# Splitting eleven items per tile instead of seven, with five differences taken by VectorE from PSUM

**Profiler page.** One profiled execution on the slowest core, in us unless ns is written; L12 is line 12 of the kernel. 1 busy time (PEld: TensorE's weight loads), 2 busy tenths in 40 slices (PEclk: granted clock), 3 DMA queues, 4 the chain that ended last, 5 costly groups with the idle time before them and its releaser, 6 DMA issues.

```text
span 1045.5 us, 11551 instructions
## 1 busy us (share of the span) xinstructions
PE 1007.8 (96%) x3261; PEld 590.5 (56%) x3261; DVE 771.7 (74%) x723; ACT 491.7 (47%) x630; POOL 813.8 (78%) x524
## 2 busy tenths in 40 slices
PE   3889999999999999999999999999999999999988
PEld 3744555555555555555555555555555555555555
DVE  4356787778787777777788777777788777777982
ACT  2153554544444554544444554454444555453443
POOL 6666889887989789887989789888989855556640
PEclk9899999999999999999999999999999999999999
DMA  8099998888998888888898888888897878779000
GB/s 160 8 203 219 204 201 180 180 182 178 198 200 174 189 176 183 181 181 179 193 203 171 192 177 184 181 180 181 190 204 167 198 176 181 177 179 218 16 1 1
DMA packets 42868, 176.27 MB, mean 169 GB/s; under 512 B 15522, under 2 KB 20130, under 8 KB 22372
## 3 DMA queue, kind: packets, MB, share of 16 engines
q1 hardware_dynamic: 34660, 173.96, 75.3%
q0 software_dynamic: 8192, 2.11, 1.9%
HBM read 172.89 MB, written 3.15 MB: 168 GB/s over the span
## 4 chain that ended last, share of the span: by engine, by line
PE 82%; DVE 5%; POOL 3%; DMA 3%; issue 2%; ACT 2%; SPq 2%; POOLq 0%; ACTq 0%; DVEq 0%
PE y L640 51%; PE y L648 17%; PE y L663 9%; POOL low L509 2%; PE xT L600 2%; DVE unsplit L1107 1%; PE xT L612 1%; DMA spread<-xcols 1%; DVE prod L1107 1%; POOL looked_up L499 1%; DMA looked_up<-in_tbl,ids_now 1%; SPq L431 1%; PE y L657 1%; DMA xcols<-xrows 1%; DVE z_kept_low L1184 0%
## 5 line engine op out<-in xcount | busy, mean ns | idle before, releaser
L509 POOL TENSOR_TENSOR low<-unsplit,high 128x1024 fp32r<-128x1024 f32 x221 | 525.1, 2389 | 120.9 <-ACT high L866 118.6
L640 PE MATMUL y<-prod,w1T 128*128 128x512 f32 x1024 | 477.8, 594 | 3.2 <-ACT kept L858 2.1
L1107 DVE TENSOR_TENSOR prod<-spread,h 128x1024 f32<-128x1024 f32 x288 | 349.6, 1216 | 122.4 <-PE y L640 105.4
L866 ACT CAST high<-unsplit 128x1024 fp32r<-128x1024 f32 x224 | 233.9, 1045 | 267.1 <-DVE unsplit L1107 266.9
L1107 DVE TENSOR_TENSOR unsplit<-spread,h 128x1024 f32<-128x1024 f32 x224 | 271.8, 1214 | 84.6 <-ACT h L852 84.6
L499 POOL DMA_INDIRECT looked_up<-in_tbl,ids_now x256 | 246.5, 963 | 66.1 <-issue 56.9
L640 PEld LDWEIGHTS y<-prod,w1T 128*128 128x128 f32 x1024 | 192.4, 190 | 162.5 <-issue 141.2
L648 PE MATMUL y<-high,w2T_high 128*128 128x512 f32 x448 | 226.7, 506 | 4.3 <-ACT high L866 4.3
L663 PE MATMUL y<-low,w2T_high 128*128 128x512 f32 x448 | 202.4, 533 | 2.3 <-POOL low L509 2.0
L648 PE MATMUL y<-high,w2T_low 128*128 128x512 f32 x448 | 177.5, 396 | 0.0
L852 ACT ACTIVATE h<-y,bias 64x512 f32<-64x512 f32 x128 | 83.3, 651 | 169.9 <-PE y L640 169.0
(11 more groups left out here) (117 smaller groups left out, 427.6 us busy)
## 6 DMA issues: line engine op xcount, KB each, us to landing
spread<-xcols SPq DMA_DIRECT2D x128, 1024.0 KB, 9.7
shifted<-xcols SPq DMA_DIRECT2D x120, 256.0 KB
looked_up<-in_tbl,ids_now POOLq DMA_INDIRECT x256
xcols<-xrows SPq DMA_DIRECT2D x32, 96.0 KB, 2.0
spread<-in_L_rec_W SPq DMA_DIRECT2D x3, 512.0 KB, 6.7
spread<-in_L_rec_W SPq DMA_DIRECT2D x1, 1024.0 KB, 11.2
wt<-in_W_top SPq DMA_DIRECT2D x2, 512.0 KB, 8.2
spread<-in_L_rec_W SPq DMA_DIRECT2D x2, 224.0 KB, 9.0
```

Of the source, the lines that this page charges most:

```text
L509: pool.tensor_tensor(low[kind][r][:, :, :], unsplit[kind][r][:, :, :], high[kind][r][:, :, :].bitcast(F32), ALU.subtract).then_inc(s_low[k ...
L640: last = pe.matmul(y[:, :], w, z[:, c, :], start=(n == 0 and c == 0), stop=(item in (LAST0, LAST1) and c == ITEM - 1))
L866: act.copy(high[kind][r][:, :, :], unsplit[kind][r][:, :, :]).then_inc(s_high[kind], 1)
L1107: dve.tensor_tensor(z, x[:, ITEM * n:ITEM * (n + 1), :], b[:, :].unsqueeze(1).to_broadcast([P, ITEM, COLS]), ALU.mult).then_inc(s_made[kin ...
```

**Starting point.**

| what | before |
|---|---|
| median of 3 runs | 1046.57 us |
| the profiled execution | 1047.29 us, span 1045.5 us |
| PE busy | 1007.8 us, 96% |
| DVE busy | 771.7 us, 74% |
| ACT busy | 491.7 us, 47% |
| POOL busy | 813.8 us, 78% |
| one ScalarE cast of a split item (x224) | 1045 ns |
| one GpSimd difference (x221) | 2389 ns |
| chain that ended last | PE 82%, DVE 5%, POOL 3%, DMA 3% |

**Computes.**

```python
e = jnp.stack([tbl_0[ids[:, 0]], ..., tbl_31[ids[:, 31]]], axis=1)      # (B, 32, 16)
x0 = h = e
for i in range(3):                                                       # W_i: (128, 32 * G)
    z = (x0[:, :, None, :] * h[:, None, :, :]).reshape(B, F * G, E)
    y = jax.nn.relu(jnp.einsum('oc,bce->boe', Ws[i], z) + bs[i][None, :, None])
    if i != 2:
        x_keep, h = (y[:, :64, :], y[:, 64:, :])
    else:
        x_keep, h = (y, y)
    xs.append(x_keep)
z = jnp.sum(jnp.concatenate(xs, axis=1), axis=2)                         # (B, 256)
h = jnp.concatenate([z, dense_ctx], axis=1)
h = jnp.maximum(h @ W_top1 + b_top1, 0.0)
h = jnp.maximum(h @ W_top2 + b_top2, 0.0)
y = h @ W_top3
```

**Change tried.** Eleven items per tile are split instead of seven: all eight of layer 2 and three of layer 1. GpSimd takes the difference of six of them. For the other five, VectorE writes the product into one pair of PSUM banks, ScalarE casts it from there, and VectorE itself subtracts from there, at the latest two products later and always ahead of the next product for the pair. To free two banks, y2 and h0 have one bank each instead of two. The weights of the three items of layer 1 are split once at the start. The kept halves of a block's four tiles stay in SBUF and are summed by one reduction per block, where they were added into an accumulator at every tile. The order of the slot, the places where ScalarE makes h0, h1 and the kept halves, the place of the transposes of the next x, and the places of the lookups on GpSimd are new.

```diff
-SLOT = [(1, 0), (1, 1), (2, 0), (1, 2), (2, 1), (1, 3), (0, 0), (2, 2), TAIL, (1, 4), (0, 1),
-        (2, 3), (1, 5), (2, 4), (1, 6), (2, 5), (1, 7), (2, 6), (2, 7)]
+SLOT = [(1, 0), (1, 1), (1, 2), (2, 0), (1, 3), (2, 1), (2, 2), (1, 4), (0, 0), TAIL, (1, 5),
+        (0, 1), (2, 3), (1, 6), (2, 4), (1, 7), (2, 5), (2, 6), (2, 7)]
...
-WHOLE2 = (2, 6)
+BY_POOL_ITEMS = [(2, 0), (1, 3), (2, 2), (2, 3), (2, 5), (2, 7)]
+BY_DVE_ITEMS = [(1, 2), (2, 1), (1, 5), (2, 4), (2, 6)]
+SPLIT1 = [(1, 2), (1, 3), (1, 5)]
...
+FOUR_AFTER, X_AFTER, SQUARES_AFTER = (1, 3), (0, 1), (1, 6)
+H0_AFTER, H1_AFTER, KEPT0_AFTER, KEPT1_AFTER = (2, 5), (2, 7), (2, 0), (2, 7)
+
+ADD_LAST_AFTER = (1, 3)
+SUM_KEPT_AFTER = (2, 0)
+SUM_LAST_AFTER = (2, 7)
+LOW_BEHIND = 2
...
-        y2 = [ps(f"y2_{p}", [P, COLS]) for p in range(2)]
-        h0 = [ps(f"h0_{p}", [P, COLS]) for p in range(2)]
+        y2 = ps("y2", [P, COLS])
+        h0 = ps("h0", [P, COLS])
...
+        pair = ps("pair", [P, ITEM, COLS])
+        halves = [pair[:, c, :] for c in range(ITEM)]
...
# TensorE
                 elif not isinstance(s[0], int) or number(s) >= 2:
-                    pe.wait_ge(s_sum2, number(s) - 2 + 1)
+                    pe.wait_ge(s_sum2, number(s) - 1 + 1)
...
# ScalarE
-                act.copy(high[kind][r][:, :, :], unsplit[kind][r][:, :, :]).then_inc(s_high[kind], 1)
+                if kind == BY_DVE and (not isinstance(e, int) or e >= RING[kind]):
+                    act.wait_ge(s_used[kind], e - RING[kind] + 1)
+                source = pair if kind == BY_DVE else unsplit[r]
+                act.copy(high[kind][r][:, :, :], source[:, :, :]).then_inc(s_high[kind], 1)
...
# VectorE
+                if kind == BY_DVE:
+
+                    if not isinstance(e, int) or e >= 1:
+                        dve.wait_ge(s_low[kind], e)
+                    else:
+                        dve.wait_ge(s_first_rows, 2 * len(FIRST_ORDER))
+                elif not isinstance(e, int) or e >= RING[kind]:
 
                     dve.wait_ge(s_used[kind], e - RING[kind] + 1)
-                z = prod[r][:, :, :] if kind == WHOLE else unsplit[kind][r][:, :, :]
+                z = pair[:, :, :] if kind == BY_DVE else (prod if kind == WHOLE else unsplit)[r][:, :, :]
...
-                dve.tensor_tensor(low[kind][r][:, :, :], unsplit[kind][r][:, :, :],
+                dve.tensor_tensor(low[kind][r][:, :, :], pair[:, :, :],
                                   high[kind][r][:, :, :].bitcast(F32), ALU.subtract).then_inc(s_low[kind], 1)
...
-                if first_of_block(t, 0):
-                    dve.tensor_copy(acc_kept[:, :], z[:, :]).then_inc(s_sum_kept, 1)
-                else:
-
-                    dve.wait_ge(s_sum_kept, number(t))
-                    dve.tensor_tensor(acc_kept[:, :], acc_kept[:, :], z[:, :], ALU.add).then_inc(s_sum_kept, 1)
...
+            def sum_kept(t):
 
                 b = t[0] + t[1] // TILES_PER_BLOCK
+                dve.wait_ge(s_kept0, number(t) + 1)
+                dve.wait_ge(s_kept1, number(t) + 1)
+                dve.tensor_reduce(z_kept[:, bass.ds(P * b, P)],
+                                  kept[:, :, :].rearrange("p t c -> p (t c)").rearrange("p (e b) -> p b e", b=P),
                                   AXIS.X, ALU.add).then_inc(s_z, 1)
...
+                    if waiting and plan.kind(s, item) == BY_DVE:
+                        split_low(s, waiting)
+                        waiting = None
                     multiply(s, item)
 
                     if waiting:
-                        split_low(s, waiting)
-                    waiting = item if mine else None
...
+                        behind += 1
+                        if behind == LOW_BEHIND:
+                            split_low(s, waiting)
+                            waiting = None
+                    if plan.kind(s, item) == BY_DVE:
+                        waiting, behind = item, 0
```

More of the change, by code:

```diff
@@ L161, in entry, with finisher @@
         return TILES_PER_BLOCK * self.steady[kind] * s[0] + self.before(kind, s[1]) + self.rank(s, item)
+    def finisher(self, s, layer):
+        ends, waiting = [], None
+        for item in self.items(s):
+            if item != TAIL and self.kind(s, item) == WHOLE:
+                ends.append(item)
+            if waiting:
+                ends.append(waiting)
+            waiting = item if item == TAIL or self.kind(s, item) != WHOLE else None
+        if waiting:
+            ends.append(waiting)
+        return [item for item in ends if item[0] == layer][-1]
     def place(self, s, item, ring):
@@ L204, in dlrm_tower @@
         w0T_tail = sb("w0T_tail", [P, P], F32R)
-        w1T = sb("w1T", [P, CHUNKS, P])
+        w1T, w1T_at = sb_at("w1T", [P, CHUNKS, P])
         w2T_high = sb("w2T_high", [P, CHUNKS, P], F32R)
         w2T_low = sb("w2T_low", [P, CHUNKS, P], F32R)
-        w2T_whole = sb("w2T_whole", [P, ITEM, P])
+        w1T_high = {item: over(f"w1T_high{item[1]}", [P, ITEM, P], F32R, w1T_at + ITEM * item[1] * P * BYTES)
+                    for item in SPLIT1}
+        w1T_low = {item: sb(f"w1T_low{item[1]}", [P, ITEM, P], F32R) for item in SPLIT1}
         wt3 = sb("wt3", [P, TOP2 // P])
@@ L242, in dlrm_tower @@
                          for kind in SPLIT]
[L244 to L255, removed]
+        unsplit, low = [], [None, [], [sb(f"low{BY_DVE}{r}", [P, ITEM, COLS], F32R) for r in range(RING[BY_DVE])]]
+        for r in range(RING[BY_POOL]):
+            raw, raw_at = sb_at(f"unsplit{r}", [P, ITEM, COLS])
+            unsplit.append(raw)
+            low[BY_POOL].append(over(f"low{BY_POOL}{r}", [P, ITEM, COLS], F32R, raw_at))
+        kept = sb("kept", [P, KEPT, COLS])
         acc_last = sb("acc_last", [P, COLS])
@@ L278, in dlrm_tower @@
         y1 = ps("y1", [P, COLS])
-        y2 = [ps(f"y2_{p}", [P, COLS]) for p in range(2)]
-        h0 = [ps(f"h0_{p}", [P, COLS]) for p in range(2)]
+        y2 = ps("y2", [P, COLS])
+        h0 = ps("h0", [P, COLS])
         h1 = ps("h1", [P, COLS])
         xT = ps("xT", [P, COLS])
-        prep = [bank[:, :].rearrange("p (a b) -> p a b", b=P) for bank in y2]
+        pair = ps("pair", [P, ITEM, COLS])
+        halves = [pair[:, c, :] for c in range(ITEM)]
+        prep = [bank.rearrange("p (a b) -> p a b", b=P) for bank in (y2[:, :], halves[0])]
         s_ids = sem("s_ids")
@@ L548, in _ @@
             begin(1)
-            for f in range(LOOKUPS_BEFORE_TAIL):
+            for f in range(4):
                 look_up(f)
             split_tail((0, -1))
-            for f in range(LOOKUPS_BEFORE_TAIL, FIELDS // TILES_PER_BLOCK):
+            for f in range(4, 8):
                 look_up(f)
-            split_tail((0, 0))
-            for f in range(FIELDS // TILES_PER_BLOCK, 3 * FIELDS // TILES_PER_BLOCK):
-                look_up(f)
+            early = of_kind(plan.items((0, 0)), BY_POOL)
+            for n in range(4):
+                if n < len(early):
+                    split_low((0, 0), early[n])
+                if n == 1:
+                    split_tail((0, 0))
+                for f in range(8 + 4 * n, 12 + 4 * n):
+                    look_up(f)
             for k in range(1, START):
@@ L638, in multiply @@
                     for c in range(ITEM):
-                        w = w2T_whole[:, c, :] if layer == 2 else (w0T, w1T)[layer][:, ITEM * n + c, :]
+                        w = (w0T, w1T)[layer][:, ITEM * n + c, :]
                         last = pe.matmul(y[:, :], w, z[:, c, :], start=(n == 0 and c == 0),
-                                         stop=(item in (LAST0, LAST1) and c == ITEM - 1))
+                                         stop=(item == plan.finisher(s, layer) and c == ITEM - 1))
                     last.then_inc(s_used[kind], 1)
@@ L645, in multiply @@
                     pe.wait_ge(s_high[kind], e + 1)
+                    w_high, w_low, of = (w1T_high[item], w1T_low[item], 0) if layer == 1 else (w2T_high, w2T_low, ITEM * n)
                     for c in range(ITEM):
-                        for w in (w2T_high, w2T_low):
-                            pe.matmul(y[:, :], w[:, ITEM * n + c, :], z[:, c, :],
-                                      start=(n == 0 and c == 0 and w is w2T_high), stop=False)
+                        for w in (w_high, w_low):
+                            pe.matmul(y[:, :], w[:, of + c, :], z[:, c, :],
+                                      start=(n == 0 and c == 0 and w is w_high), stop=False)
             def multiply_low(s, item):
@@ L661, in multiply_low @@
                 pe.wait_ge(s_low[kind], plan.entry(s, item) + 1)
+                w_high, of = (w1T_high[item], 0) if layer == 1 else (w2T_high, ITEM * n)
                 for c in range(ITEM):
-                    last = pe.matmul(accumulator(s, layer)[:, :], w2T_high[:, ITEM * n + c, :],
-                                     z[:, c, :], start=False, stop=(item == LAST2 and c == ITEM - 1))
```

(79 more changed lines are left out.)

160 lines of the change are left out of this document (80 added, 80 removed).

**Forecast.** TensorE was taken to bound the kernel, with VectorE becoming as full; 0.62 us less per tile over 32 tiles, 20 us, and about 1 us more set-up gave a stated 1026 us, range 1007 to 1045.

**Outcome.** The kernel needs nearly the same time, 0.45% less.

The changed kernel takes 1042.61 us, the median of 12 runs (1036.9 to 1047.05); in the same runs the kernel before takes 1047.15 us (1046.28 to 1049.16). The ratio is 0.9955, with a 95% interval of 0.9943 to 0.9968: faster by 4.5 us, where 20.6 were forecast (1046.57 to 1026). The runs of the changed kernel scatter over 10 us, those of before over 3. Ratios and their intervals leave out runs that are more than 1.5% above the fastest of the same kernel.

The account below looks back on a forecast made before the run.

Parts of the forecast that it names:

- the steady tile: Each tile between set-up and end: forecast to fall from 29.32 to 28.7 us, 0.62 less over 32 tiles.
- the start: Set-up before the steady tiles: about 1 us more, for the weights of three more items of layer 1.
- the loss in the middle: Steady tiles: about 0.4 us each lost as TensorE and VectorE wait for each other, giving 28.7 us per tile.
- what a split item saves: TensorE's passes per item: 1.41 us split, 1.71 whole, so 0.30 saved; four more per tile save 1.20.
- TensorE floor: TensorE's need per tile after four more splits: 28.1 us; over 32 tiles 38 us saved, a time of 1008.
- VectorE becomes as full as TensorE: VectorE's work per tile: from 22.4 us to 28.3, beside 28.1 on TensorE, mainly through five differences adding 6.1.
- the sum of four kept halves: VectorE's work per tile: tile-by-tile adding, 0.68 us, goes; about 0.5 comes back for summing four at once.
- The rival that VectorE alone holds the gain back: Theory B of the experiments: VectorE, busy 126.47 of 128.00 us, holds back all the gain; no chance given.
- The strongest way to a slower time: VectorE's in-order queue waits about 0.5 us at each of five pairs: tile 30.8 us, time near 1094; slower 0.12.

**Why the prediction was right about the steady tile and too high in the gain.**

The main cause of the measured outcome: the change made the undisturbed tile 1.20 us shorter, as forecast, but its new order on GpSimd and ScalarE lost most of the forecast gain at two places that the forecast did not have. Issuing the last two lookups of a slot, in three slots of four, one of GpSimd's differences earlier gained 9.6 us (1033.0 for 1042.6), and taking the tail's difference of the first slot with layer 1 ahead of four lookups gained 5.2 us (1037.4). With both moves the kernel takes 1028.3 us.

The sum of the forecast was 32 tiles at 0.62 us less and 1 us more of set-up, which gives 1046.6 - 19.8 + 1 = 1027.7 us; the stated 1026 is 1.7 lower than its own terms. For the 27 tiles of the middle this is 16.7 us less, and they took 14.0 less. For everything else it is 2.1 us less, and it took 9.9 us more. So the term that was mis-sized most is the start, and the loss in the middle came out near its size although its main source was another, which was luck.

- Right: what a split item saves. The forecast had 0.30 us per item from a whole item of 1.71 and a split one of 1.41, and a TensorE floor of 28.1 us per tile. The undisturbed tiles measure 28.12 us, for 29.32 before.
- Right: VectorE becomes as full as TensorE (28.3 us per tile forecast, 28.2 measured, 126.47 busy of 128.00 us). In that sum one term was too small: the sum of four kept halves was put at about 0.5 us per tile, and one reduction of 2048 columns takes 3.78 us, 0.95 per tile. With what it replaced, 3.5 us per block, it is a saving of nothing and not of 0.2 us per tile. It makes two tiles of most blocks 28.83 and 28.45 us long, 1.04 us over the floor together; with three quarters of this sum left out these tiles take 28.13. The Trainium skill, "VectorE: DVE Perf Modes", section on the perf-mode tier table, puts both tensor_tensor and tensor_reduce of fp32 at its lowest mode, and gives 2293 ns for the first at 2048 elements. Here a tensor_tensor of 1024 takes 1.22 us, in line with that, and the reduction of 2048, read with a stride, 3.78, well above the page's figure for a tensor_tensor of that size. Whether the stride or the reduction costs this, no run here shows.
- Right in one part of its cause and wrong in the main one: the loss in the middle. The forecast took 0.4 us per tile, and so a tile of 28.7 us, for two full engines that wait for each other through the PSUM pair and the single banks of y2 and h0. The mean of the 27 middle tiles is 779.7 / 27 = 28.88 us, 0.76 over the floor of 28.12, 20.4 us in all. Two tiles account for 6.4 and 5.3 us of it, the block sums for about 6, and three further tiles for 2.9. VectorE does wait for casts before it can subtract from the pair, 20.0 us in 16 waits over these tiles, but where nothing else disturbs it this is small, 1.4 us in 128, and with the lookups left out from the third block on it is 6.1 us. The single bank of y2 costs TensorE a wait of 0.45 to 0.47 us once a block, 3.2 us in all, and none with three quarters of the block sum left out; the profile shows no wait for h0 there. The long tiles come with the lookups: with them left out from the third block on, the kernel takes 1026.1 us, and the middle tiles take 28.11 to 28.98, with VectorE just as full (126.86 of 128.00 us). The change had moved ScalarE's one wait for a block's rows two casts ahead, and left the last lookups behind GpSimd's last difference of the slot. In the second of the two long tiles ScalarE began to wait 4.3 us behind the issue of the block's last lookup, where it had been 7.0 us before the change. This lookup went out at 357.67 us into DMA engines 1.00 busy and landed 8.0 us later; issued one difference earlier, at 351.53 us, it landed in 2.1 us at a share of 0.32. ScalarE's wait of 4.60 us was gone, and with it the wait of 3.54 us that it had passed on to VectorE through the pair; the tile went from 33.37 to 28.13 us. The Trainium skill, "DMA: Bandwidth & Descriptors", section on queues, rings and completion order, says that each DMA engine takes turns between its queues, a packet at a time; the trace agrees in so far as a small lookup took nearly four times as long beside full loads.
- Wrong, and the step that missed most: the start. The forecast gave it 1 us, for the weights of three more items. Counted at the same point of the work, it takes 9.5 us longer than before, up to the fifth transposes of x. In the first slot with layer 1 GpSimd had a new difference and then four lookups ahead of the tail's difference; TensorE stood 5.77 us for it and then worked at a granted clock of 0.50, its 1.2 GHz level, for four microseconds. With only that difference moved ahead the wait is 0.85 us, and the fifth transposes start 3.9 us earlier. With the last two lookups of a slot moved as well they start 6.9 us earlier. The other 2.6 us were not taken apart.
- The rival that VectorE alone holds the gain back fell short. With seven eighths of its differences left out VectorE was busy 106.75 of 128.00 us and the kernel took 1028.5 us, 14 less, so room there is worth much. But two tiles still took 34.85 and 31.43 us, and the two moves in the queues gave as much, 14.3 us, at full work. Less work on VectorE can even be lost: with three quarters of the kept sum left out the kernel took 1048.1 us, and in its trace ScalarE waited 4.5 us or more for the rows in five of six blocks, for 0 to 4.6 in the changed kernel.
- The strongest way to a slower time, a wait of 0.5 us at each of the five pairs of a tile, did not happen: over the middle the 135 differences from the pair wait 20.0 us, 0.15 each. The range of 1007 to 1045 us held the time; the gain was less than a quarter of the forecast.

What stays open: the first of the two long tiles. In it GpSimd stands still for 5 to 6 us between two lookups, always ahead of the 114th of the program, in all seven traces of the changed order that have that lookup, and for nothing the profile shows. In the kernel before there is no such stop; its gaps between two lookups are 0.3 us. In the seven traces the 114th lookup also stands at the same place of the program, so the count and the place are not told apart. That tile takes 34.48 us in the changed kernel, 32.48 with the last lookups moved, 33.67 with both moves, and 28.84 without lookups. Why it stops there, and what spared the kernel before, was not tried.

**What to carry to other kernels.**

When a change takes work off the bounding engine, read the new order of every other queue as well: for each instruction that waits for a transfer, ask what stands behind it, and for each transfer, what stands ahead of it. Issue small gathers one step early, in a stretch in which the DMA engines have room, and keep the wait for them as far behind the issue as the old order had it, here 7.0 us. A wait moved later to be safe can move another engine's wait with it: taking the rows two casts later made the kernel 13.8 us slower, since GpSimd waited for the same copy.

**What the runs showed that was not expected.**

- One lookup took 8.0 us to land with the DMA engines at a share of 1.00 to 1.02, and 2.1 us at 0.32.
- GpSimd stops ahead of the 114th lookup, at 299 to 313 us of the span, and in six of the seven traces also ahead of the 227th, 113 lookups on, for 0.9 to 3.8 us. These are the stops in the timeline of the changed kernel:

```profile
307.02 0.95 POOL L518 DMA_INDIRECT looked_up<-in_tbl,ids_now  x1 [6.22 <-issue]
...
723.68 0.96 POOL L518 DMA_INDIRECT looked_up<-in_tbl,ids_now  x1 [3.78 <-issue]
```

- VectorE's reduction over four tiles, read with a stride, takes 3784 ns for 2048 columns, 1.85 ns a column; its products take 1214 ns for 1024, 1.19 ns a column.
- Less work on a nearly full engine made the kernel no faster, and its ten runs scatter over 19 us, for 10 us in twelve runs of the changed kernel and 4 us in four runs with the lookups moved.
